# A pre-norm attention layer on eight cores: one product for the exponent bound, a new search for the engines' orders, and stores by half tiles

**Profile.** One profiled execution on the slowest core, in us unless ns is written; L12 is line 12 of the kernel. 1 busy time (PEld: TensorE's weight loads), 2 busy tenths in 40 slices (PEclk: granted clock), 3 DMA queues, 4 the chain that ended last, 5 costly groups with the idle time before them and its releaser, 6 DMA issues.

```text
span 569.8 us, 16794 instructions; the slowest of 8 cores (564.1 to 569.8 us)
## 1 busy us (share of the span) xinstructions
PE 520.0 (91%) x6144; PEld 249.0 (44%) x6144; DVE 462.0 (81%) x822; ACT 382.8 (67%) x526; POOL 38.3 (7%) x51
## 2 busy tenths in 40 slices
PE   1799989899999999889999998999999999999986
PEld 1334444344544444354444443445445444445443
DVE  5545898999999999987776785887887987888783
ACT  3434767777888878767766775777877787877110
POOL 7000000000000000000000020101111111111020
PEclk9999999999999999999999998999999999999999
DMA  8999231000120100011000079676566465457675
GB/s 196 181 173 240 83 92 59 2 3 1 40 75 3 38 3 3 1 39 39 1 3 2 2 110 151 135 163 148 110 158 163 104 147 136 127 142 165 169 129 168
DMA packets 14175, 52.77 MB, mean 93 GB/s; under 512 B 1744, under 2 KB 1744, under 8 KB 13328
## 3 DMA queue, kind: packets, MB, share of 16 engines
q0 software_dynamic: 7328, 28.05, 27.4%
q1 hardware_dynamic: 6768, 23.65, 12.7%
HBM read 51.69 MB, written 8.39 MB: 105 GB/s over the span
## 4 chain that ended last, share of the span: by engine, by line
PE 63%; DVE 15%; issue 10%; ACT 7%; DMA 4%; DVEq 0%; ACTq 0%; POOLq 0%
PE gp L1045 15%; PE stP L1110 9%; PE gp L1085 9%; PE gp L1095 9%; PE pv L1134 9%; PE gp L1055 7%; ACT PT L984 5%; PE pr L1140 4%; DMA Wo<-wo 4%; DVE PT L847 2%; DVE attnT L864 2%; DVE V L749 2%; PE gp L1032 2%; DVE stat L701 1%; DVE x L774 1%
## 5 line engine op out<-in xcount | busy, mean ns | idle before, releaser
L984 ACT ACTIVATE PT<-stP,negc 128x1024 bf16<-128x1024 f32 (+1 forms) x320 | 301.2, 982 | 85.1 <-PE stP L1112 83.8
L847 DVE TENSOR_TENSOR PT<-PT,decay 128x1024 bf16<-128x1024 bf16 (+1 forms) x320 | 191.4, 605 | 39.8 <-ACT PT L984 37.4
L1134 PE MATMUL pv<-PT,V 128*32 128x256 bf16 (+3 forms) x2560 | 100.6, 260 | 2.8 <-DVE attnT L864 1.6
L1110 PE MATMUL stP<-QT,KT 64*128 64x512 bf16 (+1 forms) x320 | 93.9, 349 | 6.1 <-ACT PT L984 5.6
L1112 PE MATMUL stP<-QT,KT 64*128 64x512 bf16 (+1 forms) x320 | 94.5, 351 | 0.0
L1140 PE MATMUL pr<-PT,ones 128*32 128x256 bf16 (+3 forms) x1280 | 81.2, 259 | 0.0
L1055 PE MATMUL gp<-Wv,xnT 128*128 128x512 bf16 x256 | 66.0, 380 | 9.7 <-DVE V L749 6.2
L1134 PEld LDWEIGHTS pv<-PT,V 128*32 128x32 bf16 x2560 | 58.8, 97 | 34.5 <-issue 31.9
L1045 PE MATMUL gp<-xnT,Wk 128*128 128x512 bf16 x256 | 67.9, 397 | 2.2 <-ACT xnT L956 1.7
L1085 PE MATMUL gp<-Wo,attnT 128*128 128x512 bf16 x256 | 64.1, 385 | 5.9 <-DMA Wo<-wo 2.6
L1095 PE MATMUL gp<-Wf,xn2T 128*128 128x512 bf16 x256 | 63.2, 380 | 2.3 <-DVE outb L783 1.5
(11 more groups left out here) (70 smaller groups left out, 442.1 us busy)
## 6 DMA issues: line engine op xcount, KB each, us to landing
xrot<-x SPq DMA_DIRECT2D x21, 512.0 KB, 3.9
x<-bfn POOLq DMA_DIRECT2D x16, 512.0 KB, 5.9
out<-outb SPq DMA_DIRECT2D x16, 512.0 KB, 4.3
xrot<-bo POOLq DMA_DIRECT2D x12, 512.0 KB, 5.8
xfirst<-x SPq DMA_DIRECT2D x4, 512.0 KB, 6.5
Wk<-wk POOLq DMA_DIRECT2D x2, 1024.0 KB, 21.9
Wq<-wq POOLq DMA_DIRECT2D x2, 1024.0 KB, 26.9
Wv<-wv POOLq DMA_DIRECT2D x2, 1024.0 KB, 34.2
```

The costliest lines, as they stand in the source:

```text
L847: v.tensor_mul(pt, pt, decay[:, off + no:off + 512].unsqueeze(1).to_broadcast([128, 2, 512 - no])).then_inc(s_pm, 1)
L984: a.activation(p_tile(g, no), st_tile(g, no), AF.Exp, bias=negc[:, c * 8 + p % 2 * 4 + p // 2:][:, 0:1]).then_inc(s_exp, 1)
L1110: t.matmul(stP[g % 2][:, no:512], KT[0:64, ks:ks + 128], QT[0:64, qs + no:qs + 512], start=True, stop=True, tile_position=(0, 0))
L1134: t.matmul(pv[x:x + 32, half * 256 + no // 2:(half + 1) * 256], V[:, vo + h * 64 + half * 32:vo + h * 64 + half * 32 + 32], p_part(g, h, a ...
```

**Timings so far.**

- device time, median of 3 (lowest to highest): 572.82 us (570.32 to 617.29)
- the profiled execution: its own time / span of its slowest core: 571.32 us / 569.8 us
- spans of the 8 cores: 564.1 to 569.8 us
- TensorE busy, in the span: 520.0 us (91%)
- TensorE loading weights (overlaps the above): 249.0 us (44%)
- VectorE busy: 462.0 us (81%)
- ScalarE busy: 382.8 us (67%)
- chain that ended last: TensorE / VectorE / issue / ScalarE / DMA: 63% / 15% / 10% / 7% / 4%

**Computes.**

```
x = x + Attn(layernorm(x))        # 16 heads of 64, causal
x = x + FFN(layernorm(x))
# Attn: q, k, v = x@W + b; scores = q k^T / 8 + decay,
#       decay[i, j] = -0.25 * log(max(i - j, 1)) for j <= i, -inf above
#       softmax(scores) @ v, then @ Wo + bo
# FFN:  W_real, W_imag = 512 x 512, unfolded from two small tensor-train factors
#       out_real = xr @ Wr^T - xi @ Wi^T + b_r;  out_imag = xr @ Wi^T + xi @ Wr^T + b_i
```

**Modification.** Three things change together.

1. Group B becomes one f32 product with a column of ones. Ahead of it VectorE multiplies the four selecting columns by the logarithms (new task BM, `bound_select`), so that the product has eight columns of output.
2. `make_orders` tries four patience lengths (the time for which the simulated TensorE prefers the next work in the planned order to work from further ahead), four rounds each, instead of one length and six rounds; the rule that let an engine stay idle for urgent work is gone; the durations of the first four transposes (0.12 instead of 0.06 us a piece) and of B change, BM is a task, and N counts as the tiling of `attn_v` when a switch is charged.
3. The output tile of 128 rows is stored in two halves of 512 columns, each after its own eviction.

```diff
-AHEAD, PATIENCE = 60, 0.3
-ROUNDS, HOLD = 6, 0.15
+AHEAD = 60
+PATIENCE = (0.1, 0.15, 0.2, 0.3)
+ROUNDS = 4
...
-PASSES = {"T": FT, "K": FT, "Q": FT, "V": FT, "N": 4, "B": 4, "O": FT, "F": FT}
+PASSES = {"T": FT, "K": FT, "Q": FT, "V": FT, "N": 4, "B": 1, "O": FT, "F": FT}
...
-            us = {"T": 0.06, "N": 0.08, "B": 0.14}.get(what, 0.216) * (k1 - k0)
+            us = {"T": 0.12 if what == "T" and n < 4 else 0.06, "N": 0.08, "B": 0.3}.get(what, 0.216) * (k1 - k0)
...
+            task("dve", ("BM", c, h), 0.12, ("BL", c, h), before and ("BM",) + before, c and ("D", ("B", c - 1, h)))
...
-                    wait = PATIENCE if q[-1][0] > first else 0.0
+                    wait = patience if q[-1][0] > first else 0.0
...
-                t += 0.09 if k[0] != mode else 0.0
-                mode, pe_at[k] = k[0], t
+                tiling = "V" if k[0] == "G" and k[1][0] == "N" else k[0]
+                t += 0.09 if tiling != mode else 0.0
+                mode, pe_at[k] = tiling, t
...
-            hold = [at for at, u in soon[:12] if at < end - HOLD and u not in begun and late[u] < end
-                    and late[u] < late[k]]
-            if hold and late[k] > end + 1.0:
-                free[engine] = hold[0]
-                continue
...
-    best, pe_at, seen = None, {k: 0.6 * i for i, k in enumerate(pe)}, {}
-    for _ in range(ROUNDS):
-        end, order, pe_at, seen = run(latest(pe_at), seen)
-        if best is None or end < best[0]:
-            best = end, order, sorted(pe_at, key=pe_at.get)
+    best = None
+    for patience in PATIENCE:
+        pe_at = {k: 0.45 * i for i, k in enumerate(pe)}
+        for _ in range(ROUNDS):
+            end, order, pe_at = run(latest(pe_at), patience)
+            if best is None or end < best[0]:
+                best = end, order, sorted(pe_at, key=pe_at.get)
...
-                    s.wait_ge(*evicted(("F", t, 1)))
-                    s.dma_start(out=dout[t * 128:(t + 1) * 128, :],
-                                in_=outb[:, (t % 2) * 1024:(t % 2 + 1) * 1024]).then_inc(s_out[t % 2], 16)
+                    for ch in range(2):
+                        s.wait_ge(*evicted(("F", t, ch)))
+                        o = (t % 2) * 1024 + ch * 512
+                        s.dma_start(out=dout[t * 128:(t + 1) * 128, ch * 512:(ch + 1) * 512],
+                                    in_=outb[:, o:o + 512]).then_inc(s_out[t % 2], 16)
...
+            def bound_select(c, h):
+
+                v.wait_ge(s_bln, 2 * c + h + 1)
+                if c >= 1:
+                    v.wait_ge(s_grp, GROUP_AT[("B", c - 1, h)] + 1)
+                else:
+                    v.wait_ge(s_cols, 16)
+                v.tensor_mul(lsel[:, 8 * h:8 * h + 8].rearrange("r (k u) -> r k u", u=2),
+                             cols[:, 16:20].unsqueeze(2).to_broadcast([128, 4, 2]),
+                             nrmx[:, 4 + 2 * h:6 + 2 * h].unsqueeze(1).to_broadcast([128, 4, 2])).then_inc(s_bsel, 1)
...
-                        t.wait_ge(s_bln, 2 * lab[1] + lab[2] + 1)
-                        if lab[1:] == (0, 0):
-                            t.wait_ge(s_cols, 16)
-                    for k in range(k0, k1):
-                        ins = t.matmul(ps[:, 2 * k:2 * k + 2], cols[:, 16 + k:17 + k].to_broadcast([128, 128]),
-                                       nrmx[:, 4 + 2 * lab[2]:6 + 2 * lab[2]],
-                                       start=True, stop=True, skip_group_check=True)
+                        t.wait_ge(s_bsel, 2 * lab[1] + lab[2] + 1)
+                    ins = t.matmul(ps[:, 0:8], cols[:, 20:21].to_broadcast([128, 128]),
+                                   lsel[:, 8 * lab[2]:8 * lab[2] + 8], start=True, stop=True)
```

More of the change, by code:

```diff
@@ L250, in make_orders @@
                   "Q": [("E", ("T", 4 * n + 3))], "N": [("SQ", n, 2 * lab[-1]), ("SQ", n, 2 * lab[-1] + 1)],
-                  "B": [("BL",) + lab[1:]], "O": [("Z", n // 4 * PAIRS + PAIRS - 1)], "F": [("E", ("T", NT + n)), n == 0 and ("WR", 7)]}[what]
+                  "B": [("BM",) + lab[1:]], "O": [("Z", n // 4 * PAIRS + PAIRS - 1)], "F": [("E", ("T", NT + n)), n == 0 and ("WR", 7)]}[what]
             of += [("dma", "w" + what.lower() + "ab"[(lab[2] // 4 if what in "KQ" else lab[2])])] if (
                 what in "KQ" and n == 0) or (what == "V" and n < 4) else []
-            us = {"T": 0.06, "N": 0.08, "B": 0.14}.get(what, 0.216) * (k1 - k0)
+            us = {"T": 0.12 if what == "T" and n < 4 else 0.06, "N": 0.08, "B": 0.3}.get(what, 0.216) * (k1 - k0)
             task("pe", k, us, *((of + [bank(groups.index(lab))]) if k0 == 0 else []))
@@ L338, in latest, with run @@
         return late
-    def run(late, seen):
+    def run(late, patience):
         left = {k: len(of) for k, (_, _, of) in tasks.items()}
         ready = {k: 0.0 for k in tasks}
-        could, coming, order = {}, {}, {}
+        could, order = {}, {}
         for e in ("act", "dve"):
             could[e], order[e] = [], []
-            coming[e] = sorted((seen[k], k) for k in tasks if tasks[k][0] in (e, "any") and k in seen)
         begun, pe_at, mode = set(), {}, None
@@ L401, in run @@
             end = t + length(k, engine)
-            soon = coming[engine]
-            while soon and (soon[0][1] in begun or soon[0][0] <= t):
-                soon.pop(0)
-            hold = [at for at, u in soon[:12] if at < end - HOLD and u not in begun and late[u] < end
-                    and late[u] < late[k]]
-            if hold and late[k] > end + 1.0:
-                free[engine] = hold[0]
-                continue
             for e in could if tasks[k][0] == "any" else [engine]:
@@ L416, in run @@
         assert len(begun) == sum(e in ("act", "dve", "any") for e, _, _ in tasks.values())
-        return free["pe"], order, pe_at, ready
-    best, pe_at, seen = None, {k: 0.6 * i for i, k in enumerate(pe)}, {}
-    for _ in range(ROUNDS):
-        end, order, pe_at, seen = run(latest(pe_at), seen)
-        if best is None or end < best[0]:
-            best = end, order, sorted(pe_at, key=pe_at.get)
+        return free["pe"], order, pe_at
+    best = None
[5 more added lines that the diff above has]
+                best = end, order, sorted(pe_at, key=pe_at.get)
     return best[1]["act"], best[1]["dve"], best[2]
@@ L446, in build_program @@
     dwo = nc.dram_tensor("wo", [D, D], F32, kind="ExternalInput").ap()
-    dcols = nc.dram_tensor("cols", [128, 20], F32, kind="ExternalInput").ap()
+    dcols = nc.dram_tensor("cols", [128, 21], F32, kind="ExternalInput").ap()
     dbv = nc.dram_tensor("bv", [1, D], F32, kind="ExternalInput").ap()
@@ L478, in build_program @@
         s_grp, s_eva, s_evd = sem("group_done"), sem("evict_act"), sem("evict_dve")
-        s_sq, s_bmax, s_bln, s_negc = (sem(n) for n in ("squared", "bound_max", "bound_ln", "negc_set"))
+        s_sq, s_bmax, s_bln, s_bsel, s_negc = (sem(n) for n in ("squared", "bound_max", "bound_ln", "bound_sel", "negc_set"))
         s_st, s_exp, s_pm, s_av = (sem(n) for n in ("scores", "exp_done", "p_masked", "av_done"))
@@ L512, in build_program @@
         cst, _ = place("cst", 4, F32)
-        cols, _ = place("cols_s", 20, F32)
+        cols, _ = place("cols_s", 21, F32)
         bq8, _ = place("bq8_s", 8, F32)
@@ L519, in build_program @@
         nrmx, _ = place("nrmx", 8, F32)
+        lsel, _ = place("lsel", 16, F32)
         bexp, _ = place("bexp", 16, F32)
@@ L618, in _ @@
                     t = i - 4
-                    s.wait_ge(*evicted(("F", t, 1)))
-                    s.dma_start(out=dout[t * 128:(t + 1) * 128, :],
-                                in_=outb[:, (t % 2) * 1024:(t % 2 + 1) * 1024]).then_inc(s_out[t % 2], 16)
-            s.wait_ge(s_out[0], 16 * NT // 2)
-            s.wait_ge(s_out[1], 16 * NT // 2)
+                    for ch in range(2):
[3 more added lines that the diff above has]
+                                    in_=outb[:, o:o + 512]).then_inc(s_out[t % 2], 16)
+            s.wait_ge(s_out[0], 16 * NT)
+            s.wait_ge(s_out[1], 16 * NT)
         @blk.gpsimd
@@ L780, in evict @@
                         if i >= 2:
-                            v.wait_ge(s_out[i % 2], 16 * (i // 2))
+                            v.wait_ge(s_out[i % 2], 32 * (i // 2))
                     o = (i % 2) * 1024 + ch * 512
@@ L893, in _ @@
                     bound_max(*n)
+                elif what == "BM":
+                    bound_select(*n)
                 elif what == "BN":
@@ L1197 @@
     ident[64:128, 129] = 1
-    cols = np.zeros((128, 20), dtype=np.float32)
+    cols = np.zeros((128, 21), dtype=np.float32)
+    cols[:, 20] = 1
     cols[:, 0:8] = bq.reshape(8, 128).T
```

**Outcome.** Change in run time: -1.6%.

The changed kernel takes 563.51 us (median of 4 runs, 561.32 to 565.97) beside 573.86 us for the kernel before in the same sessions (median of 4 runs). Some runs, such as one of these four at 617.29 us, take several per cent longer while cores of one die show a lower clock, and they are left out of every ratio here. The ratio is 0.9843, 95% interval 0.9802 to 0.9883: 1.6% or 9.0 us faster, a gain clear of the noise and under 2%. The profiled execution took 561.32 us; its slowest core spans 559.8 us.

What follows compares the result with a forecast made beforehand. TensorE was taken to bound the kernel nearly everywhere, so work taken from it shortens the run almost one for one: 572.8 - 4.8 (product) - 0.5 (stores) - 1 (planner) = 566.5 us, range 560 to 573.

Steps and rivals of the forecast that it cites:

- the product: Eight bound products on TensorE: one f32 product leaves two pieces of eight, saving 0.6 us each, 4.8 us in all.
- the stores: Tail of the run: the last store takes 3.0 us for 512 KB; with half the bytes last, 0.5 us less.
- the planner: Order on all three engines: sixteen trials instead of six and costs nearer to the rows may take 1 to 2 us; 1 counted.
- the start: TensorE's 15.0 us of waits before transposes: mostly the start of the run, said to stay.
- the two largest waits: TensorE's waits inside the run: 6.2 us on V evictions and 5.6 us on exponentials.
- slack: Chain ahead of each bound product: has slack for an added VectorE instruction of 0.1 to 0.2 us.
- The way to the other side: New orders put evictions behind long exponentials, doubling the 5.6 and 6.2 us waits: 585 us; slower by over 2%, chance 0.04.

**Why the prediction was right, and where its sum was off.**

**The outcome.** The forecast was 566.5 us within 560 to 573 and a gain under 2%; 563.51 us and a ratio of 0.9843 were measured. The sum forecast 6.3 us of gain, the chip gave 9.0 (0.0157 x 573.9). Direction, class and range were right; one term was mis-sized.

**The main cause.** The gain is made of three parts: the new orders are worth 4.5 us (ratio 0.9922 with them alone), the one f32 product, under the new orders, 4.1 us more (0.9851), and the half stores 0.5 us (0.9843). The forecast had the product and the stores nearly right; the surplus over it is the orders. The prediction counted 1 us for the planner, arguing that the waits an order could remove were small. With the orders of the change put into the kernel before, and product and stores left as they were, TensorE's waits between 60 and 318 us fell from 17.0 to 11.6 us.

**Patience is a large part of it, but not by itself.** Patience is the time for which the simulated TensorE holds out for the work planned next while work from further ahead is ready. The kernel before with 0.1 instead of 0.3 us and nothing else gained 3.0 us (0.9947, waits 11.0 us). The changed kernel limited to the old 0.3 us lost 7.3 of its 9.0 us (ratio 0.9971, waits 19.3 us). These 7.3 us are the distance between two whole orders and more than patience: a part is waits for Wo behind the middle, and in the middle the new planner's order for 0.3 us is also worse than the old planner's for the same 0.3 us. From the first K product of the second chunk to the last K product, at full clock and with the new product in both, it takes 242.5 us against 239.9 us. Which of the dropped holding rule, the new durations and the new first guess of the search does that was not tried.

**The start.** Of the 4.5 us of the orders, the short patience alone gave 3.0 us in the kernel before. Most of the remaining 1.5 us is the start of the run: the first K product starts at 19.4 us with the new orders, at 20.4 us before, still at 20.5 us when the kernel before gets the short patience, and at 19.1 us in the changed kernel with patience 0.3. So patience does not move it. The copy that brings the third transposed tile out of PSUM does (core 7 of the kernel before, then core 1 of the changed one):

```profile
15.54 1.02 ACT L956 ACTIVATE xnT<-gp 128x1024 bf16<-128x1024 bf16 x1 [0.55 <-PE gp L1032]
16.46 0.29 ACT L908 ACTIVATE stat<-stat,cst 128x1 f32<-128x1 f32 x1
17.22 0.81 DVE L711 TENSOR_SCALAR xnrot<-xfirst,stat 128x1024 bf16<-128x1024 f32 x1 [2.02 <-ACT stat L911]
18.18 1.01 PE L1032 MATMUL gp<-ident_s,xnrot 128*128 128x128 bf16 x8 [2.73 <-DVE xnrot L711]
```

```profile
14.75 0.29 ACT L920 ACTIVATE stat<-stat,cst 128x1 f32<-128x1 f32 x1 [0.30 <-DVE stat L702]
15.02 0.69 DVE L736 COPY xnT<-gp 128x1024 bf16<-128x1024 bf16 x1 [0.36 <-PE gp L1044]
15.62 0.80 DVE L710 TENSOR_SCALAR xnrot<-xfirst,stat 128x1024 bf16<-128x1024 f32 x1
16.57 1.01 PE L1044 MATMUL gp<-ident_s,xnrot 128*128 128x128 bf16 x8 [1.66 <-DVE xnrot L710]
```

Before, ScalarE makes this copy and comes to its part of the fourth tile's statistics only at 16.46 us, so that VectorE idles 2.02 us. In the new order VectorE makes the copy while ScalarE does the statistics at 14.75 us, and TensorE's wait shrinks from 2.73 to 1.66 us. The prediction had said that the start stays. No run on the chip tried the longer duration of the first transposes and the dropped holding rule apart. `make_orders` in the two kernel files can be run by itself, though: the longer duration alone, put into the old planner, gives this copy to VectorE, and the old duration, put into the new one, gives it back to ScalarE; dropping the holding rule alone does not move it and changes the simulated end by only 0.4 us (553.2 to 552.8).

**The term that was mis-sized** is the planner's: sixteen trials "may take 1 to 2 us; I count 1", where 4.5 us was measured. It looked at the two largest waits, 6.2 and 5.6 us, as something to trim a little, where the whole list of waits in the middle was 17.0 us. It took the start as fixed, where about 1 us lay. And it left out the one constant in the diff that decides how TensorE answers every such wait: 0.3 us of holding out, beside waits whose longest are 0.6 to 1.6 us.

**The product was right in mechanism and nearly in size.** The forecast was 0.6 us each, 8 x 0.6 = 4.8 us in all. At the same place of the same order the old product kept the next work back for 0.88 us, the new one for 0.21 us: 0.67 us each. But only seven of the eight save it (4.7 us), since behind the first one the next work waits for an eviction and starts 1.21 us later with either product. Under the new orders the product is worth 4.1 us (0.9922 without it, 0.9851 with it). Alone, under the old orders, it is worth 2.8 us (ratio 0.9952), since 2.0 us turned into longer waits of TensorE (17.0 to 19.0 us), 0.9 of them for the new VectorE multiply, which the prediction thought hidden by slack. So the two parts help each other a little: 2.8 + 4.5 = 7.3 us apart, 8.5 us together (0.9851). The intervals of the device times are too wide to show that. The stretch from the first K product of the second chunk to the last K product, at full clock, does show it: it shrinks from 241.1 us by 1.2 us with the product, by 0.9 us with the orders, and by 3.2 us with both. A sum of single gains misses such a 1 us.

**Luck in the sum.** The forecast of 566.5 us missed 3.5 us of the planner's part and counted 0.7 us too much for the product. That the result lies inside the range is owed to its width of 13 us as much as to the sum.

**The stores were right.** Half stores end the run 0.5 us sooner (19.9 us against 20.4 us from the start of the last O product to the end; 2.4 against 2.9 us from the issue of the last store), as forecast.

**The way to the other side did not happen.** New orders that double the waits on evictions and exponentials would have cost 12 us. Between 60 and 318 us the waits on V evictions fell from 5.4 to 3.6 us and those on exponentials from 3.7 to 3.2 us. That an order can lose much is shown all the same by the new planner's order for patience 0.3, which took 7.3 us longer, with 19.3 us of waits.

**What to carry to other kernels.**

When an order of work comes from a simulated schedule, its few policy constants deserve as much attention as the instructions: here one number was worth about 3 us in the old kernel, as much as making one product out of four, and trying several values of it kept the new planner from an order 7 us slower. Trust the simulated end only between orders made with the same table of durations. Add up all waits of the bounding engine, not the largest rows, before calling a reordering small. When work leaves that engine, expect part of it to come back as waits unless the order is planned anew (here 2.0 of the 4.0 us that six products freed between 60 and 318 us).

**What the runs showed of the hardware.**

**A switch of tiling costs about 0.09 us.** In the kernel before, between 60 and 318 us, a group's product of 512 columns (128 x 128) is followed by the next such product 216 ns after its start, by scores (64 x 128 tiles) 312 ns after it and by `attn_v` (128 x 32) 309 ns after it (medians over the eight cores): 96 and 93 ns more. The changed kernel shows the same. The two kernels that differ in patience alone give the same size as an estimate: on core 7 of both the waits fell by 6.0 us, the time from the first to the last K product by 1.5 us (305.0 to 303.5), with 48 more switches, (6.0 - 1.5) / 48 = 0.09 us (other pairs of cores give up to 0.12 us). The Trainium skill, page "TensorEngine Tiling (Array Packing)", section Key Properties, says that changing the tiling mode drains TensorE; the rows agree with that and give its size here.

**The cost of so small an f32 product does not depend on its columns.** Each piece of the bound product takes about 0.25 us for two columns of output and for eight (medians of 251 and 256 ns); pieces overlap, and those of two columns start 112 ns apart. A piece's weight load takes 185 to 202 ns, where bf16 loads of 128 x 128 take 98 ns. The Trainium skill, page "TensorE: Matmul & The Clock Gate", section "Weight-path perf modes — Fast Weight Load (FWL) and DoubleRow", says that f32 weights do not get the fast load; the trace agrees, 190 against 98 ns.

**TensorE's clock falls around waits, and that is behind part of the slowest core's time.** On core 4 of the changed kernel with patience 0.3, TensorE idled 7.26 us for the load of Wo, and what follows runs slowly (windows of TensorE: busy us, granted clock, DMA share, GB/s; then the timeline):

```profile
338.00:342.00 4.00, 4.00 (x65) 1.00 1.25 167
342.00:346.00 4.00, 0.79 (x6) 1.00 0.91 155
346.00:350.00 4.00, 0.00 (x0) 0.58 0.94 167
350.00:354.00 4.00, 3.77 (x55) 0.57 0.15 31
354.00:358.00 4.00, 3.65 (x17) 1.00 0.05 10
```

```profile
350.21 1.44 PE L1093 MATMUL gp<-Wo,attnT 128*128 128x512 bf16 x3 [7.26 <-DMA Wo<-wo]
351.58 0.60 PE L1118 MATMUL stP<-QT,KT 64*128 64x512 bf16 x1
```

The clock goes to its lower level, 1.2 GHz, in the idle time and stays there for some microseconds of full work; products of scores take 0.60 us instead of 0.38. The kernel before shows the same after 2.6 us of waiting for Wo on core 5, and once between 82 and 88 us, where the waits just before were 0.39 and 0.56 us:

```profile
78.00:80.00 2.00, 1.61 (x9) 1.00 0.50 119
80.00:82.00 2.00, 1.44 (x21) 1.00 0.36 143
82.00:84.00 2.00, 1.99 (x32) 0.90 0.00 0
84.00:86.00 2.00, 1.66 (x27) 0.50 0.80 225
...
348.00:350.00 2.00, 1.61 (x19) 0.96 1.00 197
350.00:352.00 2.00, 2.00 (x46) 0.50 1.08 203
```

Short waits do not decide it alone: core 7 of the same execution has the same two waits at the same place and keeps its full clock. Cores whose clock fell set the device time. In 25 runs of the kernel before, 41 of 200 core spans had a mean clock under 0.996 and a median of 571.5 us, the 79 at 0.999 or more one of 564.0 us; in 20 of the 25 the slowest core was one of the 41. In the 14 runs of the changed kernel, of the one with whole stores and of the one with patience 0.1, only 7 of 112 were under 0.996. At full clock the change is worth 564.0 - 557.3 = 6.7 us, while the mean span of the slowest core fell by 572.1 - 562.0 = 10.1 us. So about 3 us of the gain are what the slowest core has beside: drops of the clock and waits for Wo (in the profiled executions up to 2.6 us before, up to 1.0 us after), fewer or lighter in the changed kernel. That shorter waits caused the rarer drops fits the rows, but no run isolated it.
